# Sandwich block on eight cores: decayed C on GpSimd, the last quarter's x and two reciprocal roots on ScalarE, a shared step ahead of the last carried scan

## The diff under test

- The exponential of the summed decays (`decay_from_start`) goes from PSUM to a new buffer `started` in SBUF instead of staying in PSUM. `decay_c` moves from VectorE to GpSimd and reads `started`; the copy of its last column (`carry`) is gone, and what waited for `carry_done` waits for `cum_done`.
- The scaling of `w_o` on GpSimd moves ahead of the masks, `skip(3)` behind the first low weights, and `decay_c(1..3)` between them.
- ScalarE scales x for the last quarter (`scale_last_x`, four activations with a scale for each head), where VectorE did it.
- The reciprocal roots of the first half (`rs1`, `rs2`) were a power on GpSimd; they are now a logarithm and an exponential on ScalarE. The second half keeps the power on GpSimd.
- Both tiles of `xn2` of the first half are written by VectorE (the odd one was ScalarE's).
- TensorE: the last `scan_carried` stands between the gate and the up products of shared step 1, and the last two `project_out` and `sum_squares` behind that step; both stood behind step 0. In step 6 the down products of step 4 move from ahead of its gate products to behind them.
- VectorE does `hidden_low(1)` ahead of `residual(1)`.

```diff
@@ GpSimd
+                def decay_c(q):
+                    pool.wait_ge(sem("cum_done"), q)
+                    if q == 1:
+                        pool.wait_ge(sem("silu_c_done"), 2)
+                    if q >= 3:
+                        pool.wait_ge(sem("y_filled"), q - 1)
+                    nc.gpsimd.tensor_tensor(ce[q % 2][:], started[q % 2][:].unsqueeze(2).to_broadcast([P, 2, 2, P]), c_act[:, :, tokens(q)].unsqueeze(1).to_broadcast([P, 2, 2, P]), ALU.mult).then_inc(sem("ce_done"), 1)
...
+                scale_w_o()
                 for q in range(QS):
                     masks(q)
...
                 skip(0)
+                decay_c(1)
                 skip(1)
-                pool.wait_ge(sem("wo_loaded"), 16)
-                nc.gpsimd.tensor_tensor(w_o[:], w_o[:], over(norm_col, D_MODEL), ALU.mult).then_inc(sem("w_o_done"), 1)
                 skip(2)
-                skip(3)
                 squares(0)
                 squares(1)
-                power_1(0)
+                decay_c(2)
                 low_weights(0)
-                power_2(0)
+                skip(3)
                 low_weights(1)
+                decay_c(3)
                 low_weights(2)
@@ ScalarE
                 def decay_from_start(q):
                     act.wait_ge(sem("cum_filled"), q)
-                    nc.scalar.activation(p_cum[:, 0:2 * P], p_cum[:, 0:2 * P], ACT.Exp).then_inc(sem("cum_done"), 1)
+                    if q >= 3:
+                        act.wait_ge(sem("ce_done"), q - 2)
+                        act.wait_ge(sem("state_done"), q - 1)
+                    nc.scalar.activation(started[q % 2][:], p_cum[:, 0:2 * P].rearrange("p (g l) -> p g l", g=2), ACT.Exp).then_inc(sem("cum_done"), 1)
...
+                def out_scale():
+                    act.wait_ge(sem("ve1_done"), 1)
+                    nc.scalar.activation(log_v1[:], ve1[:], ACT.Ln).then_inc(sem("log_v1_done"), 1)
+                    act.wait_ge(sem("log_v1_done"), 1)
+                    nc.scalar.activation(rs1[:], log_v1[:], ACT.Exp, scale=-0.5).then_inc(sem("rs1_done"), 1)
+
+                def norm_scale():
+                    act.wait_ge(sem("mv2_done"), 1)
+                    nc.scalar.activation(log_v2[:].unsqueeze(2), mv2[:, :, 1:2], ACT.Ln, bias=eps[:]).then_inc(sem("log_v2_done"), 1)
+                    act.wait_ge(sem("log_v2_done"), 1)
+                    nc.scalar.activation(rs2[:], log_v2[:], ACT.Exp, scale=-0.5).then_inc(sem("rs2_done"), 1)
+
+                def scale_last_x():
+                    q = QS - 1
+                    act.wait_ge(sem("tok_filled"), QS)
+                    act.wait_ge(sem("y_filled"), q - 1)
+                    act.wait_ge(sem("state_filled"), q - 1)
+                    for h in range(HEADS):
+                        last = nc.scalar.activation(xs[q % 2][:, h, :], p_tok[:, h * P:(h + 1) * P], ACT.Copy, scale=dt[:, q * HEADS + h:q * HEADS + h + 1])
+                    last.then_inc(sem("xs_done"), 1)
...
                 decay_from_start(2)
+                out_scale()
+                scale_last_x()
+                norm_scale()
                 decay(3)
-                normalise(0)
                 decay_from_start(3)
                 high_x2(0)
@@ VectorE
                 carry_on(1)
-                decay_c(2)
                 residual(0)
                 residual_stats(0)
                 norm_stats(0)
                 decay_b(2)
                 normalise(0)
-                scale_x(3)
                 decay_scores(3)
                 low_x2(0)
                 skip_path(2)
                 carry_on(2)
-                decay_c(3)
                 gate(2)
...
                 hidden(1)
+                hidden_low(1)
                 residual(1)
-                hidden_low(1)
@@ TensorE
                 def rest_of_scan():
-                    scan_carried(QS - 1)
                     for q in range(PAIR, QS):
                         project_out(q)
                     for q in range(PAIR, QS):
                         sum_squares(q)
...
-                after_up = {0: rest_of_scan, EARLY + 2: lambda: mark(0), EARLY + 5: spread_first, FIRST_ROUTED: lambda: mark(1)}
-                amid_up = {EARLY: turn_logits, EARLY + 4: turn_comb}
+                after_up = {1: rest_of_scan, EARLY + 2: lambda: mark(0), EARLY + 5: spread_first, FIRST_ROUTED: lambda: mark(1)}
+                def end_first_half():
+                    down_all(EARLY - 2)
+                    turn_logits()
+
+                amid_up = {1: lambda: scan_carried(QS - 1), EARLY: end_first_half, EARLY + 4: turn_comb}
...
                     if s == EARLY:
                         route(1)
-                        down_all(s - 2)
                     up(s, amid_up.get(s))
```

More of the change, by code:

```diff
@@ L162, in sandwich_kernel @@
         index = alloc("index", [P, EXPERTS])
-        power = alloc("power", [P, QS])
+        power = alloc("power", [P, QS]); eps = alloc("eps", [P, 1])
         small = alloc("small", [P, XBC_TILES * (TAPS + 1) + 4 * HEADS])
@@ L204, in sandwich_kernel @@
         ce = [alloc(f"ce{i}", [P, 2, 2, P]) for i in range(2)]
-        carry = [alloc(f"carry{i}", [P, 2]) for i in range(2)]
+        started = [alloc(f"started{i}", [P, 2, P]) for i in range(2)]
         state = alloc("state", [P, 2, P])
@@ L212, in sandwich_kernel @@
         st1 = alloc("st1", [P, PAIR, 6]); mv1 = alloc("mv1", [P, PAIR, 2]); sse = alloc("sse", [P, PAIR])
-        ve1 = alloc("ve1", [P, PAIR]); rs1 = alloc("rs1", [P, PAIR])
+        ve1 = alloc("ve1", [P, PAIR]); rs1 = alloc("rs1", [P, PAIR]); log_v1 = alloc("log_v1", [P, PAIR])
         offset = alloc("offset", [P, QS])
@@ L216, in sandwich_kernel @@
         st2 = alloc("st2", [P, PAIR, 6]); mv2 = alloc("mv2", [P, PAIR, 2])
-        ve2 = alloc("ve2", [P, PAIR]); rs2 = alloc("rs2", [P, PAIR]); shift2 = alloc("shift2", [P, 1])
+        log_v2 = alloc("log_v2", [P, PAIR]); ve2 = alloc("ve2", [P, PAIR]); rs2 = alloc("rs2", [P, PAIR]); shift2 = alloc("shift2", [P, 1])
         xn2 = alloc("xn2", [P, PAIR, D_MODEL])
@@ L356, in _ @@
                 nc.gpsimd.memset(power[:], -0.5)
+                nc.gpsimd.memset(eps[:], LN_EPS)
                 nc.gpsimd.memset(ones[:], 1.0).then_inc(sem("rows_zero"), 1)
@@ L401, in skip, with scale_w_o @@
                     nc.gpsimd.tensor_tensor(xd[:, q], conv[:, 0:HEADS, tokens(q)], over(d_row, P), ALU.mult).then_inc(sem("xd_done"), 1)
+                def decay_c(q):
[5 more added lines that the diff above has]
+                    nc.gpsimd.tensor_tensor(ce[q % 2][:], started[q % 2][:].unsqueeze(2).to_broadcast([P, 2, 2, P]), c_act[:, :, tokens(q)].unsqueeze(1).to_broadcast([P, 2, 2, P]), ALU.mult).then_inc(sem("ce_done"), 1)
+                def scale_w_o():
+                    pool.wait_ge(sem("wo_loaded"), 16)
+                    pool.wait_ge(sem("small_loaded"), 16)
+                    nc.gpsimd.tensor_tensor(w_o[:], w_o[:], over(norm_col, D_MODEL), ALU.mult).then_inc(sem("w_o_done"), 1)
                 def low_weights(c):
@@ L417, in squares, with power_1, power_2 @@
                     nc.gpsimd.tensor_tensor(sq_sum[q % 2][:], sq_pair[:, 0, :], sq_pair[:, 1, :], ALU.add).then_inc(sem("sq_sum_done"), 1)
-                def power_1(i):
-                    pool.wait_ge(sem("ve1_done"), i + 1)
+                def power_1():
+                    pool.wait_ge(sem("ve1_done"), 2)
                     nc.gpsimd.tensor_tensor(rs1[:], ve1[:], power[:, 0:PAIR], ALU.pow).then_inc(sem("rs1_done"), 1)
[L423 to L426, removed]
+                def power_2():
+                    pool.wait_ge(sem("ve2_done"), 1)
                     nc.gpsimd.tensor_tensor(rs2[:], ve2[:], power[:, 0:PAIR], ALU.pow).then_inc(sem("rs2_done"), 1)
-                    pool.wait_ge(sem("xn2_even_done"), i + 1)
+                    pool.wait_ge(sem("xn2_even_done"), 2)
+                scale_w_o()
                 for q in range(QS):
@@ L449, in _ @@
                 low_weights(3)
-                power_1(1)
+                power_1()
                 low_weights(4)
-                power_2(1)
+                power_2()
                 low_weights(5)
@@ L569, in squares, with normalise @@
                     nc.scalar.activation(ysq[q % 2][:], yg[q % 2][:], ACT.Square).then_inc(sem("ysq_done"), 1)
[L571 to L576, removed]
+                def out_scale():
[16 more added lines that the diff above has]
+                    last.then_inc(sem("xs_done"), 1)
+                def normalise():
+                    act.wait_ge(sem("shift2_done"), 1)
+                    act.wait_ge(sem("t2_filled"), 1)
+                    nc.scalar.activation(xn2[:, 1, :], x1[:, PAIR + 1, :], ACT.Identity, bias=shift2[:], scale=rs2[:, 1:2]).then_inc(sem("xn2_odd_done"), 1)
                 def high_x2(i):
@@ L656, in _ @@
                     if s == EARLY - 4:
-                        normalise(1)
+                        normalise()
                     if s == EARLY - 3:
```

(19 more changed lines are left out.)

## The program it belongs to

```python
x = L0_attn_u                                   # 8 x 512 x 256
x = x + layernorm(ssm(layernorm(x)))
x = x + layernorm(moe(layernorm(x)))

# ssm: project, causal conv + silu, then a scan over the tokens
z, xBC, dt = split(u @ W_in)
dt = softplus(dt + dt_bias);  xBC = silu(causal_dwconv(xBC));  x, B, C = split(xBC)
y, _ = ssd(x * dt, -exp(A_log) * dt, B, C)      # inside a block: (C B^T * decay) (x dt)
                                                # across blocks: (C * exp(cumsum)) state
y = (y + D * x) * silu(z)
y = y * rsqrt(mean(y * y) + 1e-5) * norm_w @ W_out

# moe: 16 experts, the best 4 of each token, 176 wide, and one shared expert, 704 wide
routed = sum_e comb[n, e] * (silu(h @ w_gate[e]) * (h @ w_up[e])) @ w_down[e]
shared = (silu(h @ sh_gate) * (h @ sh_up)) @ sh_down
out = routed + sigmoid(h @ sh_gate_w) * shared
```

## Baseline

| | before |
|---|---|
| median of 3 runs | 180.8 us (180.58 to 181.5) |
| span of the profiled execution | 179.0 us (cores: 178.3 to 179.0) |
| its granted TensorE clock | 0.991 to 0.998 |
| TensorE matmul busy | 167.3 us, 93% |
| VectorE busy | 109.1 us, 61% |
| ScalarE busy | 90.7 us, 51% |
| GpSimd busy | 85.4 us, 48% |
| TensorE busy in 30 to 40, 40 to 50, 50 to 60, 60 to 70 us | 10.00, 8.17, 9.38, 9.91 us |
| TensorE busy in 70 to 80, 80 to 90, 90 to 170 us | 9.65, 9.86, 80.00 us |

### One profiled run, no edit

One profiled execution on the slowest core, in us unless ns is written; L12 is line 12 of the kernel. 1 busy time (PEld: TensorE's weight loads), 2 busy tenths in 40 slices (PEclk: granted clock), 3 DMA queues, 4 the chain that ended last, 5 costly groups with the idle time before them and its releaser, 6 DMA issues.

```text
span 179.0 us, 2864 instructions; the slowest of 8 cores (178.3 to 179.0 us)
## 1 busy us (share of the span) xinstructions
PE 167.3 (93%) x1009; PEld 144.6 (81%) x1009; DVE 109.1 (61%) x247; ACT 90.7 (51%) x161; POOL 85.4 (48%) x80
## 2 busy tenths in 40 slices
PE   5999999996889999999999999999999999999960
PEld 4677767894879989978888888888888888888850
DVE  1459988977758459655457764444455545544473
ACT  3484999833824543582265464444444444443321
POOL 7385699866568400164345644444444444440011
PEclk9999999999999999999999999999999999999996
DMA  5881800003422410025858899577668799430003
GB/s 121 190 240 18 244 6 0 2 0 88 115 39 88 114 65 0 2 47 106 234 185 212 177 190 149 153 226 204 154 148 164 136 139 105 132 66 4 0 0 117
DMA packets 11215, 19.61 MB, mean 110 GB/s; under 512 B 1840, under 2 KB 4784, under 8 KB 11200
## 3 DMA queue, kind: packets, MB, share of 16 engines
q1 hardware_dynamic: 10768, 19.27, 47.4%
q10 hardware_dynamic: 432, 0.15, 0.4%
HBM read 18.86 MB, written 0.56 MB: 108 GB/s over the span
## 4 chain that ended last, share of the span: by engine, by line
PE 59%; DVE 11%; DMA 9%; ACT 6%; issue 6%; SPq 3%; POOL 2%; DVEq 1%; POOLq 1%; ACTq 0%
PE bank L1088 12%; PE bank L1090 12%; PE bank L1089 12%; PE bank L1395 6%; PE bank L1396 5%; PE bank L1397 5%; DMA win_raw<-in_W_in 5%; DMA win_raw<-in_moe 3%; PE bank L1284 3%; DVE bank L1002 2%; SPq L336 2%; DVE conv L730 1%; ACT conv L496 1%; DVE seg_lo L1015 1%; PE bank L1244 1%
## 5 line engine op out<-in xcount | busy, mean ns | idle before, releaser
L405 POOL TENSOR_TENSOR w_lo<-win_raw,w_hi 128x768 fp32r<-128x768 f32 x15 | 27.7, 1849 | 35.2 <-ACT w_hi L562 34.6
L623 ACT ACTIVATE seg_hi<-bank 128x512 fp32r<-128x512 f32 (+2 forms) x34 | 17.8, 523 | 43.6 <-DVE bank L1002 43.6
L405 POOL TENSOR_TENSOR win_lo<-win_raw,win_hi 128x768 fp32r<-128x768 f32 (+1 forms) x13 | 23.5, 1806 | 24.5 <-ACT win_hi L562 23.9
L1015 DVE TENSOR_TENSOR seg_lo<-bank,seg_hi 128x512 fp32r<-128x512 f32 (+1 forms) x32 | 19.4, 607 | 16.8 <-ACT seg_hi L623 16.5
L999 DVE TENSOR_TENSOR weighted<-bank,spread 128x512 f32<-128x512 f32 x22 | 15.2, 692 | 23.3 <-ACT bank L613 23.1
L1088 PE MATMUL bank<-xt_hi,win_hi 128*128 128x512 f32 (+1 forms) x76 | 28.2, 371 | 0.3
L1090 PE MATMUL bank<-xt_hi,win_lo 128*128 128x512 f32 (+1 forms) x76 | 27.7, 364 | 0.0
L1089 PE MATMUL bank<-xt_lo,win_hi 128*128 128x512 f32 (+1 forms) x76 | 27.7, 364 | 0.0
L1088 PE MATMUL bank<-xt_hi,w_hi 128*128 128x512 f32 (+1 forms) x70 | 25.4, 362 | 0.0
L1090 PE MATMUL bank<-xt_hi,w_lo 128*128 128x512 f32 (+1 forms) x70 | 25.1, 359 | 0.0
L1089 PE MATMUL bank<-xt_lo,w_hi 128*128 128x512 f32 (+1 forms) x70 | 25.1, 359 | 0.0
(11 more groups left out here) (207 smaller groups left out, 348.2 us busy)
## 6 DMA issues: line engine op xcount, KB each, us to landing
win_raw<-in_moe SPq DMA_DIRECT2D x27, 384.0 KB, 4.6
spread<-comb_scratch SPq DMA_DIRECT2D x7, 256.0 KB, 6.7
spread<-comb_scratch SPq DMA_DIRECT2D x4, 224.0 KB, 5.3
spread<-comb_scratch SPq DMA_DIRECT2D x4, 192.0 KB, 6.6
spread<-comb_scratch SPq DMA_DIRECT2D x4, 160.0 KB, 4.7
x_in<-in_x SPq DMA_DIRECT2D x2, 256.0 KB, 4.3
win_raw<-in_W_in SPq DMA_DIRECT2D x2, 256.0 KB, 7.5
win_raw<-in_W_in SPq DMA_DIRECT2D x1, 512.0 KB, 9.1
```

Of the source, the lines that this page charges most:

```text
L405: nc.gpsimd.tensor_tensor(w_lo[slot_of(c)][:, w_cols(c)], raw[c % RAW_SLOTS][:, w_cols(c)], f32(w_hi[slot_of(c)][:, w_cols(c)]), ALU.subtr ...
L623: nc.scalar.activation(h_hi[s % H_SLOTS][rows, cols], hidden_bank(s)[rows, cols], ACT.Copy).then_inc(sem("h_hi_done"), 1)
L1015: nc.vector.tensor_tensor(dst, hidden_bank(s)[rows, cols], f32(h_hi[s % H_SLOTS][rows, cols]), ALU.subtract).then_inc(sem("h_lo_done"), 1)
```

## A guess before measuring

TensorE was taken to bound the kernel, with 2.4 us of gaps to win back; less 0.4 us for one new wait and 0.3 for small ones, 1.7 us of gain gave 179.1 us, range 178.3 to 180.3.

## Timing with the edit

Slower: a run takes 1.9% more time than it did.

| | before | after |
|---|---|---|
| median | 180.76 us (180.58 to 181.5) | 184.42 us (184.13 to 184.75) |
| ratio | | 1.0191, 95% interval 1.0171 to 1.0211 |
| span of the profiled execution | 179.0 us | 182.6 us (cores: 180.1 to 182.6) |

A forecast was written before the change was run, and what follows sets the result against it.

The forecast's parts named there:

- its gaps between 40 and 51 us: TensorE while the last scan quarters are worked: 1.83 us idle from 40 to 50 plus 0.6 near 51, 2.4 at most.
- The three waits that the forecast named: TensorE's largest single waits: 0.9 us for the last quarter's scaled x, 0.6 for its gate, 0.5 for the last decayed C.
- the first residual: With the decayed C and the power moved off their engines, it was to start some 0.6 us earlier.
- the first half's xn2: Normalised tiles ahead of TensorE's transposes, claimed to start about 1 us earlier.
- GpSimd's decayed C: In the scan, claimed to cost 1.03 us each on GpSimd, the last one ready near 45 us, not waited for.
- The logarithm and the exponential: First half's roots: claimed 0.22 us each, in place of a power of about 0.7 us on GpSimd.
- one new wait: On TensorE, for the last decayed scores ahead of the last inside products, expected at about 0.4 us.
- small ones: Further small new waits, expected at up to 0.5 us together, entered as 0.3 us in the sum.
- The counter-case of the forecast: Shared step's products run out before the second half's chain; with the longer GpSimd queue, 181.8 us; slower given 0.04.

## Review

### Why the prediction was wrong

It forecast a gain of 1.7 us (179.1 us); the kernel got 3.7 us slower (184.4 us).

- **What bounds the kernel.** The forecast said that TensorE bounds it, and that the gain must come from its gaps between 40 and 51 us, 2.4 us. Nothing speaks against that: from 96 to 170 us TensorE has no idle time before or after. The three waits that the forecast named (last x, last decayed C, last gate) are gone from the profile after, but that of the last gate was only hidden behind the new ones: with VectorE freed from GpSimd it is back at 0.4 us, where it was 0.6 before.
- **The step that failed: durations carried over from the old order.** The forecast let the first residual start 0.6 us and the first half's xn2 about 1 us earlier, which holds only if VectorE's other instructions last as long as before (0.16 us, 0.41 us), and asked of GpSimd only whether its results would be ready in time. To GpSimd's work beside VectorE's it gave no cost. But GpSimd's instructions had moved into the time of VectorE's. An instruction of VectorE whose tensors all lie in SBUF, and which is a scaling of one tensor or combines two, stood still until GpSimd's instruction ended: the negation of dt_y took 1.81 us for 0.17 behind the scaling of w_o, `ve` 1.13 for 0.16 behind a decayed C, the two tiles of xn2 1.43 and 1.35 for 0.41 behind low weights and a decayed C. The transposes of the first half's xn2 started 1.6 us later than before, on average over the cores, and not 1 us earlier. This is the main cause of the measured outcome. With three waits that keep GpSimd off those instructions (the scaling of w_o behind the negation of dt_y, the second decayed C behind `ve`, the low weights of chunk 1 behind both tiles of xn2), and every move of the change kept, those transposes started 1.3 us earlier than before and the kernel took 179.6 us, 4.8 us less than the changed one and 0.7% less than the one before (ratio 0.9931, 0.9908 to 0.9953). And the kernel before, with nothing of the change but without GpSimd's wait for the tile of xn2 ahead of the low weights, took 184.8 us against 181.1 on the same chip.
- **Where the 3.7 us came from.** With only the scaling of w_o held back the changed kernel took 182.2 us, 2.2 less; with only the low weights held back 181.7 us, 2.7 less. All three waits together give 4.8 us, so no gain of the third, at the second decayed C, shows beside the 4.9 us of these two. The change's own gain, 1.1 us, stands against the 4.8.
- **What the forecast did not have at all: the clock.** TensorE waited 1.2 us for the first tile of xn2 and 0.8 us for the second, with 0.41 us of transposes between, and behind that its granted clock stood at 0.50 for about 3.4 us on six of the eight cores and 6.8 us on the slowest. From the first half's transposes to the second half's those six took 1.2 to 1.6 us and the slowest 2.5 us more than the eighth, whose clock stayed at 1.00 with the same waits. With six unread matmuls in those waits, the tiles as late as ever, all clocks stayed at 1.00 and the kernel took 182.8 us, 1.7 us less. So the clock is part of what the late tiles cost, and not a cause beside them.
- **The evidence that was in the trace before.** Two things could have been read there. The same instruction `ve` took 0.16 us in the first half, with GpSimd idle, and 0.68 us in the second half, with GpSimd at work beside it:

```profile
38.15 0.16 DVE L844 SCALAR_TENSOR_TENSOR ve<-sse,mv 128x2 f32<-128x2 f32 x1
...
54.12 0.68 DVE L844 SCALAR_TENSOR_TENSOR ve<-sse,mv 128x2 f32<-128x2 f32 x1
...
52.95 1.83 POOL L405 TENSOR_TENSOR win_lo<-win_raw,win_hi 128x768 fp32r<-128x768 f32 x1
```

  It ended at 54.80 us, the low weights on GpSimd at 54.78. And the kernel before made GpSimd wait for xn2 ahead of low weights that do not read xn2. The diff took that wait away for the first half, and the forecast passed over it.
- **GpSimd's decayed C.** Forecast at 1.03 us by another instruction of the same size; it took 1.27 to 1.31 us. That cost nothing by itself: TensorE never waited for it. The logarithm and the exponential took 0.20 us each for the first root, as forecast (0.22), and 0.29 and 0.20 us for the second.
- **The size of the gain.** The forecast took 0.4 us for one new wait and 0.3 us for small ones off its 2.4 us, though it had named up to 0.5 for the small ones, and came to 1.7 us. With VectorE no longer held up, 1.20 of the 2.45 us of idle time from 40 to 60 us stayed and 1.25 came back: the wait for the decayed scores that it named was 0.2 us, and those for the last gate and for the second tile of xn2, which it did not have, 0.4 us each. TensorE reached the second half's transposes 1.6 us earlier than before on average over the cores; 1.35 us of that were left at its last expert matmul, and 1.1 us in the measured time. On the slowest core the first weights loaded behind the routing came 0.6 us earlier where all around them ran 1.4 us earlier, and TensorE waited 0.9 us behind them; the seven others had no such wait. The forecast had looked at no wait behind the second half's normalisation.
- **The counter-case of the forecast** (the second half's xn2 would come too late for TensorE, 181.8 us) did not happen: TensorE did not wait for those tiles after the change.

The Trainium skill, SBUF — State Buffer, section Who interferes with whom, states the rule that these rows bear out: VectorE's second pair of SBUF ports is GpSimd's only pair and is taken for a whole instruction, by a VectorE scaling or copy in its two-port mode and, against a GpSimd instruction that reads SBUF, by any with two inputs in SBUF; whoever comes second "fully blocks". The traces agree, with 1.81 us for 0.17 and 1.43 for 0.41 (scalings), 1.13 for 0.16 (`ve`, two inputs in SBUF), and with the instructions that it exempts: the mean and variance (0.25 us) and the scores, with one input in PSUM (0.68 us), were no slower beside GpSimd. That the scalings ran in the two-port mode no row says outright; in the kernel before a scaling of 128 x 256 by one column took 0.35 us with its tile in SBUF and 0.49 us with its tile in PSUM.

What stays open: why holding back the scaling of w_o alone gave 2.2 us, 0.5 us more than the 1.64 us by which it had delayed the first decayed scores; and why the clock fell on seven cores and not on the eighth. With the scaling of w_o held back TensorE had the same waits of 1.2 and 0.8 us, and there the clock fell on six cores and not on two.

### What to carry to other kernels

Before you move work to GpSimd, or remove or shift a wait on it, lay its new stretch over VectorE's timeline and mark every VectorE instruction with only SBUF tensors in it that scales one tensor or combines two: each, however small, may last until GpSimd's instruction ends (1.74 us for a tile of 128 x 1 here). A wait that no data asks for may be there to keep two engines apart; what it does can be read from the same instruction's time with and without the other engine at work. And count an idle gap of TensorE twice, once for itself and once for the clock that may be granted behind it: here 1.7 us of 3.7. When a wait is taken away, check too whether it hid a later one on the same path, as with the 0.4 us for the last gate here.

### What the runs showed of the hardware that was not expected

- The waiting instruction gets in between two of GpSimd: with GpSimd's wait for xn2 taken out of the kernel before, the shift started 0.07 us behind the first of two low weights in a row (3.56 us for both) and took 1.74 us, and the tile that came next met the second one and took 1.97 us. A chain of small VectorE instructions beside a busy GpSimd paid once for each of GpSimd's instructions, not once in all.
- Behind waits of TensorE of 1.2 and 0.8 us, with 0.41 us of work between them, the granted clock fell from 1.00 to 0.50 on seven of eight cores; in the kernel before, behind waits of 0.4 and 0.9 us in the same stretch, it stayed at 1.00 on all eight.
- Filling such a wait with matmuls whose product is thrown away paid: the kernel got faster by 1.7 us with 1.9 us more of TensorE work in it (1.20 + 0.72 us in the timeline).
